# A twelve-stage decoder on one core: one pass over eight tiles becomes two interleaved streams of four

**Trace summary.** One profiled execution on the slowest core, in us unless ns is written; L12 is line 12 of the kernel. 1 busy time (PEld: TensorE's weight loads), 2 busy tenths in 40 slices (PEclk: granted clock), 3 DMA queues, 4 the chain that ended last, 5 costly groups with the idle time before them and its releaser, 6 DMA issues.

```text
span 1133.2 us, 14761 instructions
## 1 busy us (share of the span) xinstructions
PE 718.2 (63%) x4950; PEld 411.0 (36%) x4950; DVE 765.2 (68%) x2766; ACT 342.3 (30%) x582; POOL 494.7 (44%) x353
## 2 busy tenths in 40 slices
PE   6874564784558745952234317778796668877785
PEld 3351231331325513531112214444453446434653
DVE  6756765347769579579999993576675665456643
ACT  2332122231215202431111114333352345234541
POOL 3653623003056017466454331465654981386411
PEclk9876876795769857995655556897896899888988
DMA  9000000000000030000000000000000000000000
GB/s 333 1 1 0 1 1 0 1 0 1 0 1 2 1 134 1 1 1 1 1 1 1 1 0 1 1 1 2 1 1 1 1 1 1 1 1 1 1 1 19
DMA packets 6442, 14.64 MB, mean 13 GB/s; under 512 B 224, under 2 KB 5472, under 8 KB 5600
## 3 DMA queue, kind: packets, MB, share of 16 engines
q1 hardware_dynamic: 6368, 13.71, 3.4%
HBM read 13.19 MB, written 0.52 MB: 12 GB/s over the span
## 4 chain that ended last, share of the span: by engine, by line
DVE 42%; PE 37%; issue 8%; ACT 7%; POOL 5%; DMA 0%; DVEq 0%; POOLq 0%; ACTq 0%
DVE scratch L1647 9%; PE psum L260 7%; DVE best L1640 6%; PE psum L327 5%; PE psum L341 3%; PE psum L353 3%; PE psum L2157 2%; DVE keys L312 2%; DVE prob L2056 2%; DVE top L435 2%; POOL rstd L230 2%; DVE xn L212 2%; DVE bn L205 1%; PE psum L1955 1%; PE psum L368 1%
## 5 line engine op out<-in xcount | busy, mean ns | idle before, releaser
L341 PE MATMUL psum<-w_c,prob 128*128 128x128 f32 x416 | 80.1, 330 | 144.9 <-POOL prob L1668 107.2
L228 POOL TENSOR_SCALAR var_eps<-mv 128x2 f32<-128x2 f32 x60 | 14.4, 239 | 289.1 <-DVE mv L207 289.0
L327 PE MATMUL psum<-keys,qT 128*64 128x512 f32 x384 | 121.5, 730 | 23.0 <-POOL keys L312 14.5
L341 PEld LDWEIGHTS psum<-w_c,prob 128*128 128x128 f32 x416 | 54.2, 165 | 190.1 <-POOL prob L1668 108.7
L524 ACT ACTIVATE prob<-prob 128x512 f32<-128x512 f32 (+1 forms) x72 | 48.2, 679 | 159.1 <-POOL prob L1665 73.3
L312 POOL TENSOR_TENSOR keys<-kcT,w_c 128x1792 f32<-128x1792 f32 (+1 forms) x24 | 79.8, 3326 | 22.2 <-PE psum L327 20.3
L543 ACT COPY probT<-psum 128x512 f32<-128x512 f32 x96 | 55.9, 585 | 107.8 <-PE psum L341 107.4
L1647 DVE MATCH_REPLACE8 scratch<-best,scratch 128x64 f32<-128x64 f32 x384 | 75.8, 256 | 0.0
L312 POOL TENSOR_TENSOR keys<-kT,w_c 128x1280 f32<-128x1280 f32 x24 | 59.3, 2477 | 32.6 <-ACT kT L243 12.2
L238 PE MATMUL psum<-w_c,xn 128*128 128x128 f32 x72 | 26.3, 450 | 70.6 <-DVE xn L212 69.8
L212 DVE TENSOR_SCALAR xn<-x_res,mv,rstd 128x128 f32<-128x128 f32 x96 | 46.6, 544 | 19.3 <-POOL rstd L230 19.3
(11 more groups left out here) (353 smaller groups left out, 1875.5 us busy)
## 6 DMA issues: line engine op xcount, KB each, us to landing
w_early<-in SPq DMA_DIRECT2D x1, 3698.0 KB, 12.5
w_early<-in_0f SPq DMA_DIRECT2D x1, 1745.0 KB, 12.1
w<-in SPq DMA_DIRECT2D x1, 1353.5 KB, 17.3
w_early<-in SPq DMA_DIRECT2D x1, 1220.0 KB, 14.5
w<-in SPq DMA_DIRECT2D x1, 1155.0 KB, 21.4
w_early<-in_0x SPq DMA_DIRECT2D x1, 1116.5 KB, 10.0
keys<-in_ctx SPq DMA_DIRECT2D x2, 512.0 KB, 7.9
x_res<-in_x SPq DMA_DIRECT2D x1, 512.0 KB, 4.2
```

What stands on the lines that cost most here:

```text
L327: mm = nc.tensor.matmul(mem[64 * b:64 * b + 64, 512 * g:512 * g + 512], a["q"][:, t * P + 64 * b:t * P + 64 * b + 64], keys[t % 2][:, 8 * ...
L341: mm = nc.tensor.transpose(mem[:, p * P:(p + 1) * P], prob[t % 2][:, p * P:(p + 1) * P], W("ident"))
```

**Starting point.**

| what | value |
|---|---|
| time, median of 3 runs | 1130.64 us (1129.59 to 1131.66) |
| span of the profiled execution | 1133.2 us |
| TensorE matmuls, busy | 718.2 us (63%), 4950 instructions |
| VectorE, busy | 765.2 us (68%), 2766 |
| ScalarE, busy | 342.3 us (30%), 582 |
| GpSimd, busy | 494.7 us (44%), 353 |
| chain that ended last | VectorE 42%, TensorE 37%, issue 8%, ScalarE 7%, GpSimd 5% |

**Task.**

```
x = x + _L0_attn_ref(_layernorm(x), ...)      # 16 heads of 8, scores times a decay
x = x + _L0_xattn_ref(_layernorm(x), ctx, ...)  # 8 gated mLSTM heads
x = x + _L0_ffn_ref(_layernorm(x), ...)       # two of 8 experts
x = x + _L1_attn_ref(_layernorm(x), ...)      # a recurrence along the tokens
x = x + _L1_xattn_ref(_layernorm(x), ctx, ...)  # 16 heads, plain softmax
x = x + _L1_ffn_ref(_layernorm(x), ...)       # spiking steps
x = x + _L2_attn_ref(_layernorm(x), ...)      # rotated unit queries and keys
x = x + _L2_xattn_ref(_layernorm(x), ctx, ...)  # softmax over the 32 largest of 64 scores
x = x + _L2_ffn_ref(_layernorm(x), ...)       # ternary weights
x = x + _L3_attn_ref(_layernorm(x), ...)      # causal, with a position bias
x = x + _L3_xattn_ref(_layernorm(x), ctx, ...)  # 16 heads
x = x + _L3_ffn_ref(_layernorm(x), ...)       # two layers of local attention and gated MLP
```

**Change tried.** The eight tiles are split into two streams of four. Each stream has its own semaphores, its own SBUF buffers and four of the eight PSUM banks, and runs all twelve stages on its own tiles; keys, head outputs and their transposes have one buffer in each stream instead of two in common. Every engine's program for a stream is a generator that yields after each operation (or a small group of them), and a table of digits for each engine says how many steps it takes of stream 0, then of stream 1, and so on in turn. Copies out of PSUM go to ScalarE; four squares in `l1f` go to GpSimd; the Newton steps after the mLSTM stage become one power on GpSimd. The excerpt shows how streams and turns are built; the stages themselves are rewritten as generators in the same manner as the functions shown.

```diff
-NSEQ, SEQ, D = 16, 64, 128
-TOK = NSEQ * SEQ
-T = TOK // P
+D = 128
+SEQ = 64
+STREAMS = 2
+TILES = 8
+T = TILES // STREAMS
+TOK = T * P
+NSEQ = TOK // SEQ
...
-        slots = {"a0": psum[:, 0:2, :], "a1": psum[:, 2:4, :], "a2": psum[:, 4:6, :],
-                 "b0": psum[:, 6:7, :], "b1": psum[:, 7:8, :]}
...
-        keys = [sb(f"keys{i}", [P, 16, P]) for i in range(2)]
-        heads_out = [sb(f"heads_out{i}", [P, D]) for i in range(2)]
-        attnT = [sb(f"attnT{i}", [P, D]) for i in range(2)]
...
+    RINGS = {"C": ((0,), (1,), (2,), (3,)), "A": ((0, 1),), "B": ((2,), (3,)), "D": ((0, 1), (2, 3))}
...
+        def stream(s):
+            sem = Sems(f"_{s}")
+            book = PsumBook()
+            tiles = slice(T * s, T * s + T)
...
+            def bank_memory(banks):
+                lo = 4 * s + banks[0]
+                return psum[:, lo:lo + len(banks), :].rearrange("p a b -> p (a b)")
...
+            x_res = x_all[:, tiles, :]
+            xn = mine("xn", [P, T, D])
+            xnT = mine("xnT", [P, TOK])
+            ctxT = mine("ctxT", [P, TOK])
+            qkT = mine("qkT", [P, 2, TOK])
+            qT, kT = qkT[:, 0, :], qkT[:, 1, :]
+            kcT = mine("kcT", [P, TOK])
+            keys = mine("keys", [P, 16, P])
+            prob = [mine(f"prob{i}", [P, 1024]) for i in range(2)]
+            probT = [mine(f"probT{i}", [P, 1024]) for i in range(2)]
...
+            heads_out = mine("heads_out", [P, D])
+            attnT = mine("attnT", [P, D])
...
+            def link(eng, name, ins):
+                links[name] = links.get(name, 0) + 1
+                ins.then_inc(sem[name], 1)
+                yield
+                eng.wait_ge(sem[name], links[name])
...
-        def copy_half_scalar(act, name, dst):
-            mem = wait_full(act, name, 0)
-            nc.scalar.copy(dst[:, 0:512], mem[:, 0:512]).then_inc(read(name), 1)
...
-        def copy_half_vector(dve, name, dst):
-            mem = wait_full(dve, name, 1)
-            wait_read(dve, name, 0)
-            nc.vector.tensor_copy(dst[:, 512:1024], mem[:, 512:1024]).then_inc(read(name), 1)
+            def copy_scalar(act, name, dst, rows=P):
+                mem = wait_full(act, name)
+                nc.scalar.copy(dst, mem[0:rows, 0:TOK]).then_inc(read(name), 1)
+                yield
...
+            def project_tensor(pe, name, terms, rows=P, after=()):
+                mem = fill(pe, name)
+                for product in after:
+                    wait_read(pe, product)
+                for i, (w, src) in enumerate(terms):
+                    mm = nc.tensor.matmul(mem[0:rows, :], w, src, start=i == 0, stop=i == len(terms) - 1)
+                mm.then_inc(full(name), 1)
+                yield
...
+            def attention_tensor(pe, a):
+                for u in range(a["steps"]):
+                    if 1 <= u <= T:
+                        yield from transposes_tensor(pe, a, u - 1)
+                    if u < T:
+                        yield from scores_tensor(pe, a, u)
+                    if 2 <= u < T + 2:
+                        yield from outputs_tensor(pe, a, u - 2)
+                    if a.get("wo"):
+                        if 4 <= u < T + 4:
+                            yield from out_tensor(pe, a, u - 4)
+                        if 3 <= u < T + 3:
+                            yield from heads_T_tensor(pe, a, u - 3)
+
+            def attention_vector(dve, a):
+                last = a["steps"] - 1
+                for u in range(a["steps"]):
+                    if 3 <= u < T + 3:
+                        yield from normalise_vector(dve, a, u - 3)
+                    if a.get("wo") and 5 <= u < T + 5:
+                        yield from residual_vector(dve, a, u - 5)
+                    if u < T and a["kind"] != "unit":
+                        yield from softmax_vector(dve, a, u)
+                    if u + 1 < T:
+                        yield from spread(dve, nc.vector, a, u + 1, "dve")
+                    if u == last:
+                        for t in range(2):
+                            yield from ln_apply(dve, a["next"], t)
...
+            def tensor(pe):
+                for stage in (l0a_tensor, l0x_tensor, l0f_tensor, l1a_tensor, l1x_tensor, l1f_tensor, l2a_tensor, l2x_tensor,
+                              l2f_tensor, l3a_tensor, l3x_tensor, l3f_tensor):
+                    yield from stage(pe)
...
+        both = [stream(i) for i in range(STREAMS)]
+        TURNS = {
+            "tensor":
+                "3121131222143541154612221151115633243311831114311905239021394614211425331412119042524253190901132114"
...
+        def take_turns(eng, part):
+            programs = [b[part](eng) for b in both]
+            for i, digit in enumerate(TURNS[part]):
+                for _ in range(int(digit)):
+                    next(programs[i % STREAMS], None)
+            for program in programs:
+                assert next(program, None) is None, part
+
+        block = ctx.enter_context(nc.Block())
+        @block.tensor
+        def _(pe):
+            take_turns(pe, "tensor")
```

More of the change, by code:

```diff
@@ L74, in __init__, with place @@
         self.record = {}
[L75 to L79, removed]
+    def place(self, name, ring, fulls, empties):
+        slots = self.RINGS[ring]
+        banks = slots[self.turn[ring] % len(slots)]
         self.turn[ring] += 1
-        before, base = self.read.get(slot, 0), self.full.get(slot, 0)
-        self.read[slot], self.full[slot] = before + reads, base + fulls
+        before = {}
+        for b in banks:
+            if self.freed[b] is not None:
+                home, value = self.freed[b]
+                before[home] = max(value, before.get(home, 0))
+        home = banks[0]
+        base = self.full[home]
+        self.full[home] += fulls
+        self.emptied[home] += empties
+        for b in banks:
+            self.freed[b] = (home, self.emptied[home])
@@ L223, in ln_pool @@
[L223 to L230, removed]
@@ new lines, in l0f_tensor @@
+                    mem = fill(pe, f"{n}.eo{p}")
+                    for e in range(2):
+                        mm = nc.tensor.matmul(mem[64 * e:64 * e + 64, :], W(f"l0f.We2_{2 * p + e}"), hidden[e],
+                                              start=True, stop=True)
+                    mm.then_inc(full(f"{n}.eo{p}"), 1)
+                    yield
+                    if p + 1 < NE // 2:
+                        yield from hidden_tensor(2 * p + 2)
+                        yield from hidden_tensor(2 * p + 3)
@@ new lines, in l0f_tensor @@
+                pe.wait_ge(sem[n + ".moe"], 4)
+                for c in range(2):
+                    yield from project_tensor(pe, f"{n}.c2s{c}", [(W("l0f.c2s2")[:, 128 * c:128 * c + 128], moe)])
+                for c in range(2):
+                    wait_read(pe, f"{n}.c2s{c}")
+                mem = fill(pe, n + ".dec")
+                for t in range(T):
+                    for c in range(2):
+                        mm = nc.tensor.matmul(mem[:, t * P:(t + 1) * P], spike[c][:, t * P:(t + 1) * P], W(f"l0f.dec{c}"),
+                                              start=c == 0, stop=c == 1)
@@ new lines, in l0f_vector @@
+                dve.wait_ge(sem["b_out"], at(n, "b_out", 1))
+                for t in range(T):
+                    dve.wait_ge(sem[n + ".centred"], t + 1)
+                    dve.wait_ge(sem["rstd"], at(n, "rstd", (T + t) // 2 + 1))
+                    nc.vector.scalar_tensor_tensor(out=x_res[:, t, :], in0=xn[:, t, :], scalar=rstd[:, t:t + 1],
+                                                   in1=x_res[:, t, :], op0=ALU.mult, op1=ALU.add).then_inc(sem["x"], 1)
+                    yield
@@ new lines, in l0f_vector, with l0f_pool @@
+                dve.wait_ge(sem["x"], at(n, "x", T))
+                yield from ln_stats_all(dve, "l1a")
+            def l0f_pool(pool):
+                n = "l0f"
+                weights(pool, "0f")
+                yield from ln_pool(pool, n, 0)
+                yield from ln_pool(pool, n, 1)
+                for rows in (cont_all, r1_all, g_all):
+                    nc.gpsimd.memset(rows, 0.0).then_inc(sem[n + ".padded"], 1)
+                    yield
+                yield from add_bias_pool(pool, n, "l0f.ln_b")
+                yield from ln_pool(pool, n, 0, T)
+                yield from ln_pool(pool, n, 1, T)
@@ new lines, in l1a_pool, with load_table @@
+            def l1a_pool(pool):
+                n = "l1a"
+                weights(pool, "1")
+                yield from ln_pool(pool, n, 0)
+                yield from ln_pool(pool, n, 1)
+                yield from add_bias_pool(pool, n, "l1a.b_out")
+            def load_table(act, use, function):
+                nc.scalar.activation(table_out[:, use:use + 1], W("ident")[:, 0:1], function)
+            L1X = attention("l1x", "plain", scale=8 ** -0.5, q=qT, k=kcT, v=v_ctx,
```

(222 more changed lines are left out.)

3379 lines of the change are left out of this document (1556 added, 1823 removed).

**Forecast.** No single engine bounds the kernel, except VectorE in the middle; elsewhere engines wait at hand-offs. Stretches of 400, 195 and 375 us make 970 us, less 25 us of overlap: 945 us, 8 in 10 between 870 and 1030 us.

**Effect.** The kernel now needs 9.7% less time.

The changed kernel takes 1021.2 us (1018.7 to 1025.4) against 1130.8 us: ratio 0.903, 95% interval 0.901 to 0.905. The forecast of 945 us (870 to 1030) had the direction and, near its slow end, the range; of the 186 us that it promised, 110 came.

A forecast was written before the change was run, and what follows sets the result against it.

The forecast's parts named there:

- The mechanism: Whole kernel: each engine gets a second, independent piece of work for the waits at hand-offs between engines.
- its way to the slow side: Fixed table blocks ready work, single buffers bring waits back: near 1160 us; chance of slower by over 0.2%: 0.13.
- the first stretch: First 500 us: 330 us of VectorE and 323 us of TensorE, filled to 82%, take 400 us.
- the middle: 500 to 700 us, picking each head's largest scores: VectorE is the limit, busy 187.13 us; stays near 195 us.
- the last: Final 433 us: 329 us of TensorE, filled to 88%, take 375 us.
- overlap across stages: Streams also overlap across the bounds of stages, put at 25 us off the 970 us of the three stretches.
- Moved copies: About forty copies out of PSUM, 0.69 us each, some 28 us, go to ScalarE; VectorE falls to 735 us.
- Table loads: More table loads on ScalarE, 1.28 us each, as two streams mix functions; a cost without a total.
- Sharing with GpSimd: Harder shared use with GpSimd: a tile's normalisation takes 0.33 us in a quiet place, 0.54 us on average.
- Single buffers: For keys and head outputs, waits return in each of two short pipelines; part of the 1160 us case.

**Why the prediction was right, and only just.**

**The mechanism was right, and the order decides whether it works: one stream's work falls into the other's waits.** With the operations, buffers and PSUM banks of the changed kernel kept, the two streams one after the other took 1576.6 us, turns by whole stages 1552.4 us, one step each in turn 1231.6 us, a table that sets stream 1 a constant 60 us behind 1152.7 us, and the change's own table 1021.2 us. The kernel before took 1130.8 us. So the split into short streams costs 446 us while they do not overlap, and the order of the change takes 555 us back. VectorE was busy for 706 to 730 us in all five orders, so on VectorE the difference is waiting; on TensorE it is in part the clock, as its matmuls took 856.4 us in series and 695.9 us in the change's order (last section). Two things stay open, as neither was run: how much of the 110 us comes from the 44 us of work that VectorE lost, and whether the one pass over eight tiles would gain from an order fitted in the same way.

**That splitting alone does not pay, the prediction had only as its way to the slow side.** It put the case that a fixed table blocks ready work, with single buffers, at 1160 us. Tables with a constant lag came out there, at 1164.0 us (30 us) and 1152.7 us (60 us). One step each in turn took 1231.6 us: two streams in step do not fill each other's waits, since both want the same engine and then both want the next. With the streams level, TensorE stood 15.0 us at the start of the last stage while both streams were with the other three engines. Every other order that was run is slower than the kernel before. The prediction gave no reason why the change's own table would not block, so that the direction came out was in part luck.

**The term that was mis-sized is how full the engines get.** The prediction cut the kernel at 500 and 700 us. It filled VectorE in the first stretch to 82% (500 down to 400 us), left the middle at 195 us, filled TensorE in the last to 88% (433 down to 375 us), and took off another 25 us for overlap across stages. Measured at the same number of VectorE instructions the stretches took 434, 186 and 402 us (467, 159 and 396 us at the same number of matmuls). By the first count the first stretch is 34 us longer than forecast, the last 27 us, and the middle 9 us shorter; with the 25 us, which the three already hold, that is the whole miss of about 76 us. VectorE fills 288.39 / 434 = 66% of the first stretch, as before (330.29 / 500): the stretch shrank in proportion to VectorE's work. TensorE fills 77% of the last, after 76%; what fell there is its own busy time, from 329.00 to 307.97 us, at a granted clock of 0.90 after 0.85. Over the whole span VectorE went from 68% to 71% and TensorE from 63% to 68%.

**The last stage gained least.** It is a quarter of the kernel, and its last 1293 matmuls took 258.2 us after 275.6 us; the wait of VectorE for ScalarE's squares is 50.6 us, as it was 50.3 us. A likely reason, argued and not tested: before, eight tiles ran through this stage as a pipeline with up to seven steps between the first and the last operation of a tile, so other work stood in the waits already, and the change cut these to three. A second reason is measured: the subtraction of the maxima on VectorE, 16 times, took 30.5 us in place of 21.2 us, held up by GpSimd (last section).

These are the waits of VectorE, the changed kernel first and then the kernel before (us in total, times, longest):

```profile
DVE len_sq L1890 <- ACT scratch L1963: 50.6, 15, 8.2
...
DVE rden L491 <- PE psum L398: 17.1, 11, 5.8
```

```profile
DVE rden L463 <- PE psum L353: 52.0, 26, 4.4
DVE len_sq L2027 <- ACT scratch L2092: 50.3, 13, 8.7
```

The wait for the head outputs of the attention stages fell from 52.0 to 17.1 us; there the change worked.

**The costs that the prediction named were small.** Moved copies: of VectorE's 28 copies out of PSUM 22 went, and their time fell from 21.8 to 4.1 us, 17.7 us against a forecast of about forty copies and 28 us. VectorE fell to 721 us all the same, forecast 735; the rest of its 44 us is other work. Table loads: 28 in place of 12, 20.5 us on an engine that is busy for 38% of the span. Sharing with GpSimd: the normalisation went from 544 to 593 ns on average; in the last stage it cost more, as told above. Single buffers: with two buffers in nearly all places again the kernel took 1016.0 us, so they cost about 5.2 us. The Trainium skill, "Perfetto Trace Analysis", section "Optimization Strategy", says that a gap which keeps coming back, on the engine that should be saturated, can mean that there is not enough memory for the next tile, in buffers or tile sizes. GpSimd, busy for 52%, is not that engine here: its wait for the key buffer, 71.5 us, went away, its idle time fell by 9.3 us, and the kernel gained 5.2 us.

**What to carry to other kernels.**

Splitting the work into independent streams is worth nothing by itself: the same two streams ran between 10% faster and 39% slower than the single pass, by their order alone. Where a table fixes the order on each engine, as here, the streams have to be out of step, so that one's wait falls on the other's work. A constant lag of 60 us was not enough (1152.7 us): the 131 us from there to the fitted order are more than the whole gain of 110 us, so the order has to be part of the plan and of the forecast. A second stream does not fill an engine to any share one likes: VectorE went from 68% to 71% of the span and TensorE from 63% to 68%. That stages which already run many tiles deep gain little is likely from the last stage, but was not tested.

**What the runs showed that I had not expected.**

TensorE's granted clock was lower where TensorE waited more, and so in these runs a wait cost a second time. The same 4950 matmul records took 695.9 us in the changed kernel (TensorE busy for 68% of the span, mean granted clock 0.816) and 856.4 us with the streams in series (54%, 0.697). At the lower of the two levels, 1.2 GHz, matmuls were under way for 222 us in the first and 544 us in the second; half of the difference, 161 us, is what the busy time grew by. With one step each in turn they took only 707.7 us at a mean clock of 0.738, so the mean over the span does not give the busy time by itself. The 384 score matmuls show the two levels: a record lasts 592 ns in the median at the higher (2.4 GHz) and 1061 ns at the lower, and 252 of them ran wholly at the higher one in the changed kernel, 118 in series (busy us, mean ns; idle before; the changed kernel first, then in series):

```profile
L353 PE MATMUL psum<-keys,qkT 128*64 128x512 f32 x384 | 120.3, 754 | 21.7 <-POOL keys L339 11.0 <-issue 4.6 <-DVE keys L339 2.5
```

```profile
L353 PE MATMUL psum<-keys,qkT 128*64 128x512 f32 x384 | 144.3, 893 | 36.9 <-POOL keys L339 28.0 <-issue 4.4 <-ACT qkT L274 3.1
```

A VectorE operation with two SBUF inputs took almost four times as long as its shortest run when GpSimd was in its way: subtracting the maxima in the last stage, 128x512, took from 691 to 2654 ns, with a median of 2326 ns; before the change the median was 1195 ns.

```profile
L1924 DVE TENSOR_TENSOR prob<-prob,top x16: 691/2326/2654, 782.8 to 978.9; 128x512 f32<-128x512 f32 x16
```

```profile
L2056 DVE TENSOR_TENSOR prob<-prob,top x16: 691/1195/2630, 887.0 to 1082.4; 128x512 f32<-128x512 f32 x16
```

The traces show what holds it. In the changed kernel 13 of the 16 began while GpSimd had a sum or a product of 128x1024 under way (L2028, L2031), and each of them ended 0.55 us after that had ended; the other three ran beside no GpSimd operation and took 0.69 us. Before the change it was the same: eight ended 0.55 us after such a sum or product, and the other eight took 0.69 us, two of these while GpSimd's power of 128x16 ran. First one held up in the changed kernel, then one beside the power in the kernel before:

```profile
798.21 2.34 POOL L2028 TENSOR_TENSOR scratch<-scratch 128x1024 f32<-128x1024 f32 x1
798.48 2.62 DVE L1924 TENSOR_TENSOR prob<-prob,top 128x512 f32<-128x512 f32 x1
```

```profile
907.12 2.93 POOL L2132 TENSOR_TENSOR len_inv<-len_inv,minus_half 128x16 f32<-128x16 f32 x1
908.59 0.69 DVE L2056 TENSOR_TENSOR prob<-prob,top 128x512 f32<-128x512 f32 x1
```

The Trainium skill, "SBUF — State Buffer", section "SBUF: two separate sides", has a VectorE operation with two SBUF inputs and a GpSimd operation that reads SBUF lock a shared pair of ports for a whole instruction, the later one blocked. The sums and products agree with that; the power, 2.93 us long, did not hold VectorE, so not every GpSimd operation does so for its whole length.
